# A four-layer graph network on one core: TensorE signals every second edge sum, by two

**Profile.** How to read it: one execution, slowest core, us unless ns; L and a number is a source line. 1 busy time by engine, 2 the same in 40 slices (tenths; PEclk the granted TensorE clock), 3 DMA queues, 4 the chain that set the end, 5 groups by cost and what they waited for, 6 DMA issues and landing times. The chain is left out here.

```text
span 5735.3 us, 56211 instructions
## 1 busy us (share of the span) xinstructions
PE 3350.6 (58%) x11120; PEld 2189.6 (38%) x11120; DVE 3251.7 (57%) x10255; ACT 1812.8 (32%) x4253; POOL 3297.3 (57%) x3410
## 2 busy tenths in 40 slices
PE   0477777777642555555554456565565465656656
PEld 0355555555431333333333333333333333333333
DVE  8577777777983555555567344444447343434435
ACT  2244444444692333333336322222226100000000
POOL 5566666666004666666653666666662466666664
PEclk9788888899775766776777677777777776777776
DMA  3444444444114333333333444444443433333333
GB/s 90 117 108 110 108 112 109 109 111 108 46 45 122 91 93 91 93 90 89 93 104 115 109 111 115 114 110 115 110 114 114 142 98 97 92 100 99 97 94 107
DMA packets 290665, 586.90 MB, mean 102 GB/s; under 512 B 63201, under 2 KB 170717, under 8 KB 290334
## 3 DMA queue, kind: packets, MB, share of 16 engines
q0 software_dynamic: 159456, 440.74, 29.8%
q1 hardware_dynamic: 100322, 108.64, 6.2%
q10 hardware_dynamic: 30556, 33.94, 2.1%
HBM read 530.98 MB, written 52.10 MB: 102 GB/s over the span
## 5 line engine op out<-in xcount | busy, mean ns | idle before, releaser
L519 POOL DMA_INDIRECT X<-table,src_tab x2490 | 2374.3, 954 | 1798.5 <-issue 686.1
L639 PE MATMUL psum<-X,onehot 128*128 128x259 f32 x4980 | 1930.1, 526 | 1243.5 <-issue 602.3
L639 PEld LDWEIGHTS psum<-X,onehot 128*128 128x128 f32 x4980 | 1119.9, 252 | 1844.8 <-issue 1170.1
L1280 DVE SCALAR_TENSOR_TENSOR A<-A,psum 128x259 f32 x1660 | 702.0, 423 | 1316.4 <-remote 674.6
L1280 DVE SCALAR_TENSOR_TENSOR A<-A,same_tab,psum 128x259 f32 x1620 | 778.3, 480 | 584.1 <-remote 266.9
L509 POOL DMA_INDIRECT X<-table,src_tab x832 | 794.3, 955 | 533.4 <-issue 230.7
L780 ACT ACTIVATE onehot<-G,zero_col,ecols 128x128 f32<-128x128 bf16 x1660 | 699.2, 482 | 1007.2 <-remote 322.0
L648 PE MATMUL psum<-H,G 128*128 x1664 | 601.7, 449 | 361.2 <-DVE G L1368 215.4
L626 PE MATMUL psum<-X,onehot 128*128 128x259 f32 x1664 | 556.2, 420 | 3.8 <-DVE A L1280 3.1
L648 PEld LDWEIGHTS psum<-H,G 128*128 128x128 f32 x1664 | 318.3, 215 | 552.3 <-issue 516.1
L780 ACT ACTIVATE onehot<-onehot,zero_col,coef 128x128 f32<-128x128 bf16 x832 | 350.7, 482 | 269.7 <-DVE coef L1411 77.5
(11 more groups left out here) (367 smaller groups left out, 2850.6 us busy)
## 6 DMA issues: line engine op xcount, KB each, us to landing
X<-table,src_tab POOLq DMA_INDIRECT x3322
plain<-rows_dram ACTq DMA_DIRECT2D x168, 160.0 KB
plain<-rows_dram SPq DMA_DIRECT2D x104, 256.0 KB
table<-H SPq DMA_DIRECT2D x21, 906.5 KB, 6.4
x_dram<-X SPq DMA_DIRECT2D x21, 896.0 KB, 4.1
X<-x_dram SPq DMA_DIRECT2D x14, 896.0 KB, 6.5
table<-A SPq DMA_DIRECT2D x7, 906.5 KB, 7.5
G<-x_dram SPq DMA_DIRECT2D x7, 896.0 KB
```

The costliest lines, as they stand in the source:

```text
L519: pool.indirect_dma_start(ring[:, s % SLOTS, :], None, table, bass.IndirectOffsetOnAxis(src_tab[:, s:s + 1], 0)).then_inc(sem(f"batch_in{s ...
L639: pe.matmul(psum[:, k % ACC_BANKS, 0:W], hots[:, k % HOTS, :], ring[:, k, :], start=True, stop=True).then_inc(sem("used"), 1)
L1280: stt(total, total, same, psum[:, t % ACC_BANKS, 0:W], ALU.mult, ALU.add).then_inc(sem("sum_added"), 1)
```

**Starting point.**

- time, median of 3: 5743.92 us (5740.11 to 5749.6)
- profiled execution: 5737.08 us, span 5735.3 us
- PE, busy: 3350.6 us (58%)
- DVE, busy: 3251.7 us (57%)
- POOL, busy: 3297.3 us (57%)
- ACT, busy: 1812.8 us (32%)
- mean granted clock of TensorE: 0.757
- steps of pass 2 (adds of L1280): from 1795 to 3000 us
- steps of passes 3 and 4: from 3182 to 5724 us

**Reference program.**

```python
edge_index = jnp.stack([src, dst])
h = jnp.maximum(_layernorm(x, axis=-1), 0.0)
x = x + _L0_gnn_ref(h, L0_gnn_weight, L0_gnn_bias, edge_index, edge_weight)   # hyperbolic, edge weights
h = jnp.maximum(_layernorm(x, axis=-1), 0.0)
x = x + _L1_gnn_ref(h, edge_index, L1_gnn_W, ...)
h = jnp.maximum(_layernorm(x, axis=-1), 0.0)
x = x + _L2_gnn_ref(h, edge_index, L2_gnn_W, L2_gnn_a)
h = jnp.maximum(_layernorm(x, axis=-1), 0.0)
x = x + _L3_gnn_ref(h, src, dst, L3_gnn_w_neigh, L3_gnn_w_self, L3_gnn_b_self)

# _L1: softmax over the edges of a target, in float32
scores = h_src @ a_s + h_tgt @ a_t
mx = jnp.maximum(jax.ops.segment_max(scores, tgt, num_segments=N), -1000000000.0)
ex = jnp.exp(scores - mx[tgt])
se = jax.ops.segment_sum(ex, tgt, num_segments=N)
attn_weights = ex / (se[tgt] + 1e-10)
agg = jax.ops.segment_sum(h_src * attn_weights[:, None], tgt, num_segments=N)
# _L2: edge_e = exp(-leaky_relu(score_src[src] + score_dst[dst])), sum over src of edge_e * h[dst], elu
# _L3: mean of feat[src] over the edges of dst, then two products
```

**Change tried.** TensorE adds 2 to `used` behind every odd step and nothing behind an even one, in the three passes that use `sum_step`. All waits on `used` keep their values; pass 1 keeps its signals.

```diff
@@ -37,6 +37,7 @@
 ACC_BANKS = 4
+PAIR = 2
@@ -55,7 +56,7 @@
-assert S % SLOTS == 0 and SLOTS == 2 * GR
+assert S % SLOTS == 0 and SLOTS == 2 * GR and GR % PAIR == 0 and S_REAL % PAIR == 0
@@ -636,8 +637,10 @@
                     pe.wait_ge(sem("hot_1"), i * (SLOTS // BATCH) + (k // BATCH + 1))
                     batch_in(pe, q, i, k // BATCH)
                 pe.wait_ge(sem("sum_added"), i * SLOTS + (base(q) + k + 1))
-                pe.matmul(psum[:, k % ACC_BANKS, 0:W], hots[:, k % HOTS, :], ring[:, k, :],
-                          start=True, stop=True).then_inc(sem("used"), 1)
+                ins = pe.matmul(psum[:, k % ACC_BANKS, 0:W], hots[:, k % HOTS, :], ring[:, k, :],
+                                start=True, stop=True)
+                if k % PAIR == PAIR - 1:
+                    ins.then_inc(sem("used"), PAIR)
```

**After the run.** Slower: a run takes 1.5% more time than it did.

The changed kernel takes 5826.12 us (5813.57 to 5833.54, 7 runs) against 5736.06 us for the kernel before (5727.74 to 5749.6, 8 runs, the first three among them). The ratio is 1.0154, with a 95% interval of 1.0139 to 1.0169: slower by 90 us. The profiled execution took 5838.26 us, with a span of 5836.5 us.

A forecast was written before the change was run, and what follows sets the result against it. Gathers were taken to fill 1,040 us of a pass of about 1,200 us, with TensorE and the adder setting roughly the last 13%. 5,744 + 45 + 5 = 5,794 us, shaded to 5,785 us, range 5,650 to 5,880 us.

The forecast's parts named there:

- Ring space that comes late sets the last part of each pass, so late signals lengthen it: Passes 2 to 4: TensorE and the adder, through late ring space, set roughly the last 13% of each pass.
- Signals removed give nothing: Passes 2 to 4: dropping 1,245 of 2,490 signals gives back nothing, as no price on one was seen.
- An even sum at a turn is released one sum later, 1.5 us for each of three stages: Pass 2, softmax turns: held even sums cost 1.5 us a stage, three stages, 41 groups, 188 us if nothing hides it.
- A quarter of it is exposed, 45 us: Pass 2: of the 188 us of delay at the softmax turns, a quarter lengthens the run, 45 us.
- Passes 3 and 4 lose 5 us, as banks and slots come back later: Passes 3 and 4: later return of banks and of hot and ring slots adds about 5 us.
- The whole at 5,785 us: Whole kernel: 5,794 us by the sum, shaded to 5,785 us; chance 0.55 slower, 0.17 within 0.2%.
- since the rings hide some: Whole kernel: the rings were taken to hide some of the delay, so 5,794 us was shaded to 5,785 us.
- The rival, that two sums for each hop cut sparse stretches and end at 5,600 us: Sparse stretches: two sums per hop free a quarter of POOL's 569 us of waits, ending at 5,600 us; chance 0.28 faster.

**Why the kernel became slower, and where the prediction was right and wrong.**

The main cause: TensorE's program of pass 2 has a small transpose for the softmax behind sums 8, 10, 12 and 14 of each group of 20, thus between the halves of a pair. An even sum that is done is no longer announced until TensorE has waited for the turn's input, done the turn and done one sum more. VectorE's add of that sum, and the row work that stands behind the add and feeds the next turn, wait as long. Holding back only the signals at these four places, 165 in all, cost 107 us (1.9%). The whole change, 1,245 signals, cost 90 us when first measured and 100 us on another chip. With all these pairs kept and the four transposes moved one sum later, so that none stood inside a pair, it cost 47 us, and 66 of the 91 us that pass 2 had lost were back. Merging the other signals of pass 2 alone cost 14 us, and merging those of passes 3 and 4 alone 14 us. These parts come to 135 us where the whole cost 90 and 100, so they do not simply add; why is open. With the pairs moved by one sum, so that no turn stood inside one, pass 2 took 1190.9 us, as long as with single signals (1190.7 us), though as a whole that kernel was 57 us slower, from passes 3 and 4.

Point by point:

- **"Ring space that comes late sets the last part of each pass, so late signals lengthen it": in line with the trace.** In pass 2 the waits of GpSimd, which gathers, for a sum's signal went from 90.6 us in 55 times to 199.5 us in 90.
- **"Signals removed give nothing": right.** The trace of before showed adds 0.54 us apart with a signal each, so no price of a signal could be seen. With 373 signals fewer in pass 2 and no turn inside a pair, the pass differed by 0.2 us. The Trainium skill, in "TensorE: Matmul & The Clock Gate", section "The cost: per-tile semaphore tail", says that increments on completion serialize and states 26.3 ns for each. An estimate from that page for 373 of them is 10 us; these traces show none of it (one profile of each kernel). TensorE is idle for some 40% of pass 2 (694 us busy in 1,205 us), so there is room to hide it.
- **"An even sum at a turn is released one sum later, 1.5 us for each of three stages": right in kind, somewhat high in size.** In the group at 2407 us before and at 2423 us after, the three stretches from one row work to the next went from 0.93, 1.43 and 0.92 us to 2.15, 2.12 and 2.19 us. That is 3.2 us a group where 4.6 us were forecast. If every group is like this one, it comes to 131 us for 41 groups; the forecast had 188 us.
- **"A quarter of it is exposed, 45 us": this step failed.** Pass 2 lost 82 us when first measured and 91 us in the experiments (1281.8 us, against 1190.7 us with single signals on another chip), so 44% and 48% of the 188 us, or 63% and 70% of the 131 us that one group's stretches give. The quarter had no row behind it. There were rows that spoke for more: before the change, TensorE already waited at the turn behind sum 10 in 33 of 41 groups, so the chain of row work had little slack. The sum also left out the first stage. Add 8 stands ahead of the row work that feeds the turn behind sum 10, and it too was held: TensorE waited there 127.8 us in 41 groups instead of 83.5 us in 33.
- **"Passes 3 and 4 lose 5 us, as banks and slots come back later": right in sign, too small in size.** The change in these two passes alone cost 14 us (0.23%, interval 0.12% to 0.33%). Pass 3 took 1191.8 us with pairs and 1192.1 us without, though TensorE's waits for an add there went from 137.8 to 329.4 us: they took the place of other waits. The loss is in pass 4, 1220.9 against 1206.5 us, and it was the same (1223.1 us) with the pairs moved by one sum.
- **"The whole at 5,785 us": low.** It moved by 90 us, where 41 us were forecast against the 5,744 us then known. The sum gave 5,794 us and was shaded down by 9 us "since the rings hide some"; no row stood behind that, and it went the wrong way. The 5,826 us measured lie in the forecast's range, but that range, 5,650 to 5,880 us, also held times well below the kernel before.
- **The rival, that two sums for each hop cut sparse stretches and end at 5,600 us: not seen.** No kernel with pairs was faster than its kernel before.

A second effect goes with the first. In pass 2 the granted clock of TensorE fell from 0.70 to 0.66, and nearly the same number of matmul records (1980 and 1981) took 724 instead of 694 us. With the turns outside the pairs the clock was 0.71, and they took 681 or 694 us. A likely reading is that the longer idle times at the turns put TensorE more often at the lower of its two levels, and part of the loss can be matmuls that run longer. An estimate of its most is the 30 us by which the records grew, about a third of the 82 us; how much of it reaches the end of the pass was not parted from the held signals. The Trainium skill describes in the same page, section "A second HAM failure mode: psum-queue depth-cycling", that a TensorE which often idles briefly between groups of matmuls (bf16 with 512 columns there) moves between its clocks and loses throughput. The trace agrees in so far as the clock moves within one group of steps of the changed kernel: it is 0.84 from 2405 to 2412 us, and 0.50, which is 1.2 GHz, over the turns. But the idle time between the two, 6.09 us ahead of the first turn, is not a brief one:

```profile
2405.00:2412.00 7.00, 4.51 (x13) 2.33 (x12) 5.08 (x13) 3.46 (x9) 5.37 (x6) 0.84 0.42 114
...
2424.00:2433.00 9.00, 7.23 (x19) 4.85 (x20) 5.17 (x19) 0.42 (x3) 4.57 (x5) 0.50 0.27 74
```

The kernel before also has 0.50 over its turns near 2408 us, so this stretch shows the low level and not the loss; only the mean of the pass does.

Open: why pairs cost some 15 us in pass 4, where a later return of banks and slots is a candidate that no run tried alone; why TensorE's waits grew most at the first turn, by 153 us when first measured, though add 6 ahead of it is not held behind a turn (99.0 us in all on another chip, where the waits at the second turn were 237.3 us); why moving the turns one sum later left 25 us in pass 2, of which the pairs elsewhere may be up to 19 us (1209.4 us with them alone, 1190.7 us with single signals); and why the pairs shifted by one made pass 3 44 us longer, which is argued (a sum held behind five small products, with VectorE's score work behind its add) and was not tried alone.

**What to carry to other kernels.**

Before a signal is merged with the next one, list what stands between the two on the engine that signals, and what the waiting engine has behind its wait. If that work soon feeds what stands in between or the next thing of its kind, both engines wait in turn, as in pass 2. In pass 3 small products stood between two halves as well, but their input came four adds ahead, and merging cost nothing. Here, holding 165 signals in the wrong places cost 107 us, and merging many more elsewhere cost 14 us at a time. When a forecast needs an exposed share, look at how often the engine already waits at that place: 33 of 41 groups spoke against a quarter. That this gives the share itself is not shown.

**What the runs showed of the hardware.**

An add can be let go long after TensorE's records of its sum end. In the changed kernel the eighteen records of sums 0 to 8 of a group end with the row at 2412.47 us, which is sum 8. The add at 2418.97 us is add 6, which waits for the signal of sum 7, and the records of sum 7 end by 2412.12 us. ScalarE and VectorE next moved at 2418.79 and 2418.97 us, over 6 us behind, and the profile names no engine for the wait:

```profile
2409.72 2.40 PE L640 MATMUL psum<-X,onehot 128*128 128x259 f32 x5
...
2412.47 1.03 PE L640 MATMUL psum<-X,onehot 128*128 128x259 f32 x2 [0.36 <-issue]
...
2418.79 0.88 ACT L783 ACTIVATE onehot<-G,zero_col,ecols 128x128 f32<-128x128 bf16 x2 [6.93 <-remote]
2418.97 0.48 DVE L1283 SCALAR_TENSOR_TENSOR A<-A,same_tab,psum 128x259 f32 x1 [6.01 <-remote]
```

The kernel before has the same in its sparse stretches, where adds come 2.8 and 4.2 us apart while TensorE's four banks are full. Ends of matmuls are modelled in the records, so this may be work or waiting that they don't show; no run told them apart. The other surprise is the spread between measurements: the kernel before took 5736 us when first measured, and 5645 and 5658 us on the two chips of the experiments. The most is 1.6%, as much as the change itself makes. The chip of the first measurement is not on record, so whether the chip or the time makes the difference is not shown.
